# Fused transformer kernel: a reordered first batch, GpSimd making the low parts of the shared weights, and routing, weight and row work moved one batch ahead

## The edit

In the first batch, VectorE makes the scorer weight and the first turned rows' low part straight behind the scaling of the rows; GpSimd makes the low parts of the shared weights. ScalarE makes both halves' high parts ahead of the first turned rows. Scaling of later batches' rows, the last batch's positions and destinations, the splits of the first two experts' weights and the transposes and split of the first expert's rows are done a batch (or a stage) earlier. The loops of VectorE and ScalarE are unrolled over the 8 batches. In the second stage the work for the first expert's rows is gone.

```diff
+                def low_parts(f):
+
+                    cols = slice(f * HF, (f + 1) * HF)
+                    for k, (w2, w_sb) in enumerate(((wsg2, wsg), (wsu2, wsu))):
+                        pool.wait_ge(ws_high, 2 * f + k + 1)
+                        pool.tensor_tensor(w2[:, 1, cols], w_sb[:, cols], w2[:, 0, cols], ALU.subtract)\
+                            .then_inc(ws_low, 1)
+
                 root_guess(0)
+                low_parts(0)
+                norm_guesses(0)
                 for h in range(2):
                     mine = before[1][:, h * HP:(h + 1) * HP]
                     link(pool.affine_select(out=mine, in_=ones_bf[:, 0:HP], compare_op=ALU.is_gt, fill=0.0,
...
                 norm_guesses(0)
+                low_parts(1)
                 root_guess(1)
...
+                def expert_low(i):
+
+                    dve.wait_ge(we_high, i + 1)
+                    dve.tensor_tensor(wge2[i][:, 1, :], wge[i][:], wge2[i][:, 0, :], ALU.subtract)
+                    dve.tensor_tensor(wue2[i][:, 1, :], wue[i][:], wue2[i][:, 0, :], ALU.subtract).then_inc(we_low, 1)
+
+                def first_rows_low():
+
+                    for k, (c0, c1) in enumerate(((0, 512), (512, CAP))):
+                        dve.wait_ge(xgT_high, k + 1)
+                        dve.tensor_tensor(xgT0[:, 1, c0:c1], tx[k][:, 0:c1 - c0], xgT0[:, 0, c0:c1],
+                                          ALU.subtract).then_inc(xgT_ready, 1)
 
                 def body(b, i, first=False, last=False):
+                    more = b < B - 2
                     silu_up(b, 0)
                     if first:
-                        low_parts(1)
+                        ln_b(b + 1, 1 - i)
                         route_a(b)
-                    else:
-                        if not last:
-                            ln_d(b + 1, 1 - i)
+                    elif not last:
+                        if b == 1:
+                            ln_d(b + 1, 1 - i, (2, 3))
                         route_c(b)
-                    more = not (isinstance(b, int) and b >= B - 2)
                     silu_up(b, 1)
                     if first:
                         ln_d(b + 1, 1 - i)
                         route_b(b)
-                    else:
+                    elif not last:
                         route_d(b)
                         if more:
                             ln_a(b + 2, i)
@@ -565,6 +574,8 @@
                     if first:
                         route_d(b)
                         save_scaled(b)
+                    if last:
+                        expert_low(0)
                     if more:
                         ln_b(b + 2, i)
                     if not last and not first:
@@ -575,30 +586,35 @@
                     silu_up(b, 6)
                     if first:
                         route_b(b + 1)
+                    if last:
+                        expert_low(1)
                     if more:
                         ln_c(b + 2, i)
+                        if not first:
+                            ln_d(b + 2, i, (0, 1))
                     silu_up(b, 7)
+                    if more:
+                        ln_d(b + 2, i, (0, 1) if first else (2, 3))
                     if not last:
                         save_scaled(b + 1)
+                    if b == B - 2:
+                        route_c(b + 1)
+                        route_d(b + 1)
...
                 ln_d(0, 0)
+                dve.wait_ge(small_loaded, 4 * DMA)
+                dve.tensor_tensor(rs9[:, E:E + 1], rs9[:, E:E + 1], normw[:], ALU.mult).then_inc(rs9_ready, 1)
+                turned_low(0, 0)
                 ln_a(1, 1)
                 ln_c(0, 0)
...
-                low_parts(0)
-                turned_low(0, 0)
-                ln_b(1, 1)
-                in_turn(dve, body)
...
+                for b in range(B):
+                    body(b, b % 2, first=b == 0, last=b == B - 1)
+                first_rows_low()
...
+                def expert_high(i, up):
+
+                    act.wait_ge(we_loaded, 4 * DMA)
+                    if not up:
+                        act.activation(wge2[i][:, 0, :], wge[i][:], ACT.Copy)
+                    else:
+                        act.activation(wue2[i][:, 0, :], wue[i][:], ACT.Copy).then_inc(we_high, 1)
...
-                        if j == 0 and first:
-                            high_parts(1)
+                        if last and j in (2, 3, 4, 5):
+                            expert_high(*divmod(j - 2, 2))
...
                 high_parts(0)
+                high_parts(1)
                 turned(0, 0)
...
+                for k, (c0, c1) in enumerate(((0, 512), (512, CAP))):
+                    act.wait_ge(xt_done, 1)
+                    act.activation(xgT0[:, 0, c0:c1], tx[k][:, 0:c1 - c0], ACT.Copy).then_inc(xgT_high, 1)
                 save_shared(B - 1)
...
+                def turn_first_rows():
+
+                    pe.wait_ge(xgr_loaded[0], DMA)
+                    pe.wait_ge(xnT_low, B)
+                    pe.wait_ge(hT_saved, B)
+                    for s in range(CT):
+                        t = pe.transpose(tx[s // 4][:, (s % 4) * P:(s % 4 + 1) * P], xgr[0][:, s, :], ident[:])
+                    t.then_inc(xt_done, 1)
...
-                            if j == 7 and not first:
+                            if j == (6 if b == B - 2 else 7) and not first:
                                 positions(b + 1)
...
+                turn_first_rows()
                 down_part(B - 1, SB - 1)
...
-                turned_high(0, 0)
...
-                for k in range(2):
-                    turned_low(0, 0, k)
...
-                turn(0, 0, 0)
                 body(0, first=True)
```

More of the change, by code:

```diff
@@ L154, in recurrent_layer @@
         wue2 = [sb(f"wue2{i}", [D, 2, FR], F32R) for i in range(2)]
+        xgT0 = sb("xgT0", [D, 2, CAP], F32R)
+        xt_done, xgT_high, xgT_ready = sem("xt_done"), sem("xgT_high"), sem("xgT_ready")
         wd_loaded = [sem(f"wd_loaded{i}") for i in range(2)]
@@ L252, in stage1 @@
             HF = FS // 2
[L254 to L262, removed]
             @block.sync
@@ L359, in _ @@
                                             base=HP - h * (P - 1), pattern=[[0, HP]], channel_multiplier=2 * h - 1))
-                norm_guesses(0)
+                low_parts(1)
                 root_guess(1)
@@ L451, in ln_c, with ln_d @@
                     lc.done()
-                def ln_d(c, i):
-                    for w in range(W):
+                def ln_d(c, i, rows=range(W)):
+                    for w in rows:
                         t = dve.tensor_scalar(xn_all[:, c, w, :], xn_all[:, c, w, :], mv[i][:, w, 0:1],
                                               rstd[i][:, w:w + 1], ALU.subtract, ALU.mult)
-                    t.then_inc(xn_ready, 1)
+                    if W - 1 in rows:
+                        t.then_inc(xn_ready, 1)
                 def turned_low(c, i):
@@ L588, in _ @@
                 ln_d(0, 0)
+                dve.wait_ge(small_loaded, 4 * DMA)
+                dve.tensor_tensor(rs9[:, E:E + 1], rs9[:, E:E + 1], normw[:], ALU.mult).then_inc(rs9_ready, 1)
+                turned_low(0, 0)
                 ln_a(1, 1)
                 ln_c(0, 0)
-                dve.wait_ge(small_loaded, 4 * DMA)
-                dve.tensor_tensor(rs9[:, E:E + 1], rs9[:, E:E + 1], normw[:], ALU.mult).then_inc(rs9_ready, 1)
                 dve.wait_ge(consts, 2)
-                low_parts(0)
-                turned_low(0, 0)
-                ln_b(1, 1)
-                in_turn(dve, body)
[L598 to L601, removed]
+                for b in range(B):
+                    body(b, b % 2, first=b == 0, last=b == B - 1)
+                first_rows_low()
             @block.scalar
@@ L731, in body @@
                             positions(b)
-                        if isinstance(b, int) and b == 1 and j == 0:
+                        if b == 1 and j == 0:
                             positions(b)
@@ L749, in sem @@
                 return s2.enter_context(nc.semaphore(name))
-            xgT2 = [sb(f"xgT2{i}", [D, 2, CAP], F32R) for i in range(2)]
+            xgT2 = [xgT0, sb("xgT1", [D, 2, CAP], F32R)]
             acte = [sb(f"acte{i}", [P, RB, CAP]) for i in range(2)]
@@ L769, in stage2 @@
             wgu_loaded = [sem(f"wgu_loaded{i}") for i in range(2)]
-            xgT_high = sem("xgT_high")
-            xt_done, xgT_ready, egu_done, esilu_done = sem("xt_done"), sem("xgT_ready"), sem("egu_done"), sem("esilu_done")
+            egu_done, esilu_done = sem("egu_done"), sem("esilu_done")
             eact_ready, edn_done, eo_saved = sem("eact_ready"), sem("edn_done"), sem("eo_saved")
```

## The computation

```
x = L0_attn_x                      # (8, 512, 128)
xn = _layernorm(x, axis=-1)
s = _L0_attn_ref(xn, ...)          # 16 heads, local window 128 plus 32 top-scored keys, + residual
g = _silu(_L0_ffn_ref(xn, ...))
return x + s * g

# _L0_ffn_ref
xn = xf * rsqrt(mean(xf * xf) + eps)
logits = xn @ router_w.T
topk_p, topk_i = top_k(softmax(logits), 2);  rw = topk_p / sum(topk_p)
dispatch = order[:, :capacity]     # the first tokens of each expert, in token order
xg = xf[dispatch]
gate = silu(einsum('ech,ehi->eci', xg, rg));  up = einsum('ech,ehi->eci', xg, ru)
eout = einsum('eci,eih->ech', gate * up, rd)
shared = silu(x @ sg) * (x @ su) @ sd          # sg, su: 128 x 1024
return shared + routed
```

## Baseline

| what | value |
|---|---|
| median of 3 runs | 748.18 us (746.4 to 748.35) |
| the profiled execution: time, span of the trace | 748.35 us, 746.6 us |
| TensorE (PE) busy | 708.7 us, 95% |
| VectorE / ScalarE / GpSimd busy | 67% / 56% / 59% |
| PE busy in 80 to 110 us | 29.41 of 30 us |
| destinations of batch 7 written (VectorE, line 518) | 170.16 us |
| batch 7's 8 indirect stores issued by GpSimd | 171.12 to 180.92 us |
| first load of expert rows issued | 182.21 us |
| median load of an expert's rows, issue to landing | 3.5 us |

### One profiled run, no edit

The page is one execution under the profiler, slowest core; times in us unless marked ns, Lnnn a source line. Parts: engine busy times, 40 slices in busy tenths (PEclk is TensorE's granted clock), DMA queues, the critical chain, the costliest instruction groups (busy, mean ns, idle before and its releaser), DMA issues.

```text
span 746.6 us, 21748 instructions
## 1 busy us (share of the span) xinstructions
PE 708.7 (95%) x7746; PEld 599.2 (80%) x7746; DVE 498.2 (67%) x2087; ACT 420.8 (56%) x1460; POOL 441.8 (59%) x602
## 2 busy tenths in 40 slices
PE   2999999998899999799999999999999999999996
PEld 2888889887899998577887877877877887878865
DVE  5986776754444453387778678588588588587772
ACT  3232332233343433388769578598588588587692
POOL 4585555644513250078758758678587587587571
PEclk9999999999899999999999999999999999999998
DMA  7940000002134320100001001001001001010010
GB/s 189 287 131 22 23 29 29 29 28 65 47 97 137 104 83 20 33 12 20 2 13 41 17 16 38 12 13 39 13 12 38 13 16 34 13 34 16 13 48 15
DMA packets 44612, 34.37 MB, mean 46 GB/s; under 512 B 4704, under 2 KB 39520, under 8 KB 44512
## 3 DMA queue, kind: packets, MB, share of 16 engines
q1 hardware_dynamic: 39552, 23.48, 11.2%
q0 software_dynamic: 4096, 8.40, 4.0%
q10 hardware_dynamic: 864, 1.18, 0.6%
HBM read 20.98 MB, written 12.06 MB: 44 GB/s over the span
## 4 chain that ended last, share of the span: by engine, by line
PE 56%; DVE 2%; ACT 1%; issue 0%; POOL 0%; DVEq 0%
PE bank L1283 8%; PE bank L180 7%; PE bank L1321 7%; PE bank L1334 7%; PE bank L181 6%; PE bank L182 6%; PE bank L1265 5%; PE bank L1293 4%; PE bank L1259 4%; PE bank L1349 1%; DVE late L1457 1%; PE bank L1385 0%; ACT ex L1549 0%; DVE sm L1420 0%; DVE vv L1444 0%
## 5 line engine op out<-in xcount | busy, mean ns | idle before, releaser
L1549 ACT ACTIVATE ex<-sm,nmx 128x160 f32<-128x160 f32 x512 | 211.7, 425 | 7.8 <-DVE nmx L1420 7.8
L1628 POOL TENSOR_TENSOR prob<-ex,rec 128x512 f32<-128x512 f32 x128 | 132.9, 1039 | 99.2 <-DVE rec L1429 99.2
L1420 DVE CUSTOM_DVE_ANT_0 sm<-bank,maskb 128x160 f32<-128x160 f32 x512 | 133.3, 321 | 30.0 <-PE bank L1265 13.9
L1559 ACT ACTIVATE pT<-bank 128x512 f32<-128x512 f32 (+1 forms) x160 | 74.7, 509 | 101.4 <-PE bank L1321 101.4
L1549 ACT ACTIVATION_READ_ACCUMULATOR ex<-sm,nmx 128x1 f32 x512 | 101.3, 198 | 0.0
L632 ACT ACTIVATE sil<-bank 128x512 f32<-128x512 f32 x64 | 38.3, 598 | 110.4 <-PE bank L182 110.2
L348 POOL DMA_INDIRECT xg_dram<-xn_all,dest_all x64 | 65.2, 1018 | 29.9 <-issue 17.1
L1637 POOL DMA_INDIRECT g_st<-eo_dram,gd x64 | 62.6, 978 | 20.9 <-issue 13.3
L672 PEld LDWEIGHTS bank<-wsd,acts 128*128 128x128 f32 x512 | 66.4, 191 | 10.2 <-DVE acts L527 5.3
L527 DVE TENSOR_TENSOR acts<-sil,bank 128x512 f32<-128x512 f32 x64 | 43.5, 686 | 41.2 <-PE bank L182 34.0
L672 PE MATMUL bank<-wsd,acts 128*128 128x128 f32 x512 | 68.0, 276 | 2.9 <-DVE acts L527 2.9
(11 more groups left out here) (227 smaller groups left out, 1741.2 us busy)
## 6 DMA issues: line engine op xcount, KB each, us to landing
xg_dram<-zeros SPq DMA_DIRECT2D x1, 2560.0 KB, 10.8
xgr<-xg_dram SPq DMA_DIRECT2D x8, 320.0 KB, 3.5
eo_dram<-late SPq DMA_DIRECT2D x8, 320.0 KB, 2.8
wge<-in_L_ffn_rg SPq DMA_DIRECT2D x8, 256.0 KB, 3.7
wue<-in_L_ffn_ru SPq DMA_DIRECT2D x8, 256.0 KB, 3.8
wde<-in_L_ffn_rd SPq DMA_DIRECT2D x8, 256.0 KB, 2.9
xn_all<-in_L_attn_x SPq DMA_DIRECT2D x8, 128.0 KB, 3.5
xg_dram<-xn_all,dest_all POOLq DMA_INDIRECT x64
```

The lines of the kernel that those rows point to most:

```text
L1420: t = dve.tensor_tensor_reduce(out=sm[w % 2][:, c0 + c, :], in0=o[:, c * KEYS:(c + 1) * KEYS], in1=maskb[:, w, :], scale=-1.0, scalar=BIG, ...
L1549: t = act.activation(ex[w % 2][:, c, :], sm[w % 2][:, c, :], ACT.Exp, bias=nmx[w % 2][:, c:c + 1], scale=-1.0, accum_out=ssum[w % 2][:, c: ...
L1559: act.activation(turned_to(k, h), turned_from(k, h), ACT.Copy).then_inc(turn_evac[k][h], 1)
L1628: t = pool.tensor_tensor(dst[:, w, :, :], ex[w % 2][:, :, k0:k1], rec[w % 2][:].unsqueeze(2).to_broadcast([P, HG, k1 - k0]), ALU.mult)
```

## Expected

TensorE was taken to set the pace, so only the lead-in and the seam could shorten the path: 748.2 - 3.0 (lead-in) - 2.4 (seam path) - 2.7 (clock) = 740.1 us; predicted 740.0, range 738.2 to 743.5.

## Timing with the edit

Run time went down by 1.0%.

The changed kernel took 739.63 us (median of 4 runs, 739.25 to 741.3) where the kernel before took 747.65 (746.4 to 748.35): a ratio of 0.9896, 95% interval 0.9877 to 0.9916, so 8 us less. Its profiled execution took 739.25 us, with a span of 737.3; before it was 748.35 and 746.6.

A forecast was written before the change was run, and what follows sets the result against it.

The forecast's parts named there:

- the lead-in: Time before the first gate product: earlier scorer weight and turned rows' low part start it near 13.1 us, 3 us saved.
- the batches: Inside the eight batches TensorE is almost always busy, so other engines' work that only moves there is worth little.
- the seam between the stages: Last down product to first expert product: the gap shrinks to near 2 us, 2.4 us less path.
- a clock that stays up: At the first expert products: the shorter gap avoids 5.5 us at half speed, 2.7 us more saved.
- The rows were there in time: Before the first expert's transposes: last batch's destinations come about 3 us earlier, so the row load lands about when wanted.
- GpSimd makes the low parts of the weights beside VectorE at no cost to it: First batch: GpSimd has both low parts ready in time, at about 1.2 us each.
- its case for a slower kernel: Late row load stalls TensorE, clock drops, first-batch waits between GpSimd and VectorE eat the early gain: 751 us; slower 0.03.

## Review

### Why the prediction was right in its total, and wrong in two of its terms

The prediction was 740.0 us with a range of 738.2 to 743.5; 739.63 was measured. The total was right by luck: a term that was too large (the lead-in) stood beside one of nearly the same size that it had left out (the batches).

**The main cause of the 8 us is the seam between the stages**, from the last down product of the first stage to the first expert products of the second; the unrolled loops of VectorE and ScalarE come second. Putting the whole seam back in the changed kernel brought 744.38 us, a ratio to the kernel before of 0.9944 in place of 0.9896: 3.6 us by the ratios, 5.1 us by the trace, measured where the scores are transposed. Unrolling the loops, alone on the kernel before, brought 745.34 us, ratio 0.9965, 2.6 us.

**Seam, right and rightly sized.** The forecast was 2.4 us less path and 2.7 us from a clock that stays up. The gap from the last down product to the first expert product shrank from 4.45 to 1.13 us; less the 0.71 us of transposes now ahead of it, that is 2.6 us. The forecast had the gap near 2 us; with the transposes counted in it is 1.84. From the first expert product to the transposes of the scores the kernel takes 5.66 us at granted clock 1.00, where the kernel before took 8.24 at 0.50 until shortly after 194 us: 2.6 us. The rows were there in time, as forecast: the last batch's destinations were written 17.1 us ahead of the last down product's end (163.52 and 180.61) where they had been 13.9 us ahead (170.33 and 184.20), so 3.2 us earlier, and TensorE shows no wait ahead of the rows' transposes. With only these rows' transposes put back into the second stage the clock stayed at 1.00 and the kernel took 741.64 us, 1.4 us more by the ratios and 1.5 in the trace, path alone. With everything of the seam put back the clock fell again, to 0.50, and the same stretch took 7.32 us in place of 5.66.

**Lead-in, wrong in size: 3 us forecast, 0.8 measured.** The lead-in is the time up to the first gate product, forecast at 13.1 us and measured at 15.36, against 16.16 before. The step that failed is that GpSimd makes the low parts of the weights beside VectorE at no cost to it. Its two subtracts of 1.25 us held two multiplies of VectorE, 1.24 and 1.19 us long, which take 0.20 and 0.16 without them, and these stand ahead of the first row scaling; that is 2.07 us of the 2.26 by which the forecast was missed, and the other 0.19 are first rows that landed later. The prediction had named such waits between GpSimd and VectorE only in its case for a slower kernel, with no price in the sum. With GpSimd's first subtracts moved behind its norm guesses both multiplies took 0.16 us and the gate product came 2.1 us earlier after the rows' landing: 9.10 us behind VectorE's first operation, just where the forecast had it (13.1 less 4.00). The Trainium skill has this on the page "SBUF — State Buffer", section "SBUF: two separate sides": GpSimd and VectorE's operations with two inputs in SBUF contend for one pair of ports, as an exclusive lock for the whole instruction. The trace agrees, as both of VectorE's operations end within 0.03 us of GpSimd's.

**The lead-in was also the wrong place to count.** I took a lead that TensorE has at its first product to be kept to the end. The 0.8 us were 0.41 at batch 2's transposes. With GpSimd's first subtracts moved and 2.1 us more of a lead, only 0.5 were left there, because TensorE then waited 1.06 and 1.03 us for VectorE in the first batch. VectorE limits that batch: TensorE was slow for its first 12 products of 512 columns in the changed kernel and for 6 or 7 in three runs with the same first batch, and of the 1.1 us that this made at the turned rows in batch 0 only 0.1 was left at those in batch 1, counted from VectorE's first operation. And GpSimd goes on holding VectorE there: its later subtracts lie beside the low part of the turned rows (1.44 us in place of 0.68) in the changed kernel, and, with the first subtracts moved, beside two more small operations (1.18 and 1.14 us). With the first batch put back into its old order the kernel took 739.4 us, ratio 0.9885 against 0.9896: this part of the change is worth nothing that can be measured.

**The batches, left out: 0 forecast, 3.5 us measured in the trace.** The prediction said that work that only moves inside the batches is worth little since TensorE is busy almost always, 29.41 of 30 us. But the idle 0.6 us in each batch were a wait for VectorE, found five times (2.9 us in the list of waits), and four of them are gone. The unrolling of the loops, which the prediction did not price, did that: the batches' pitch, the time from one batch to the next, fell from 21.1 to 20.4 us (64.53 to 146.26 in four) with the loops unrolled alone, and 2.6 us came off the time. In the loop, VectorE's chained operations of 0.16 us followed each other 0.1 us later, and it reached the third product of a batch late. Moving the row scaling added some 0.9 us more by the trace (pitch 20.45 to 20.22), which the times don't resolve (740.49 us with it put back, ratio 0.9897 against 0.9896). That it is the wait on a count held in a register that costs the 0.1 us was only argued: the run unrolled everything in the loop, ScalarE's too.

The parts make 5.1 (seam), 2.6 (loops), 0.9 (row scaling) and 0.3 (lead-in), 8.9 us in the trace, against 9.5 between the two traces at the same mark; the rest lies within what the start of the first rows (up to 0.7 us) and the clock's fall differ from run to run. All of these are single traced executions.

### What to carry to other kernels

Ahead of moving work to GpSimd, look at what VectorE does in the same microseconds: a short operation on the path can become as long as GpSimd's whole instruction. A lead is worth only what is left of it behind the next engine that is full, so follow it through marks down the trace and don't count it where it arises. And treat a change of form, such as unrolling a loop of chained small operations, as a change of times: the list of waits shows whether TensorE waits on that engine each round.

### What the runs showed that I had not expected

- The fall of the clock doesn't go by the length of the gap alone. With 3.1 us from the last down product to the first expert product and transposes between, the clock stayed at 1.00; with the whole seam back it was 0.74 on average in the window from 182 to 183 us, and already 0.50 from 182.5 on, within 2 us after TensorE's last down product (180.68) and before any other product. In the kernel before it fell between 187.0 and 187.5 us, 3 us after the end at 184.20. What makes this difference stays open.
- In the first batch TensorE's products of 512 columns start every 0.43 us and later every 0.23, though the granted clock is given as 1.00 there. Per column the 0.43 is what the expert products of 320 columns show at granted clock 0.50 (every 0.27 us). How long it lasts differs between runs with the same first batch, 12 products or 6 to 7.
- In the kernel before, the batch's own scaling on GpSimd held VectorE in each of the batches 2 to 6 too: adding the counts, an operation of 8 columns, took 0.91 us in place of 0.17. With the loops unrolled it still did, but TensorE no longer waited for VectorE's products there.
- From the transposes of the scores to the end, in code that is the same, eight traces took between 548.0 and 550.1 us. A change of 1 us isn't told by one profile's span.
